# VectorE's order of work in the last expert's tail of an eight-core attention and expert-choice FFN layer

**Trace summary.** How to read it: one execution, slowest core, us unless ns; L and a number is a source line. 1 busy time by engine, 2 the same in 40 slices (tenths; PEclk the granted TensorE clock), 3 DMA queues, 4 the chain that set the end, 5 groups by cost and what they waited for, 6 DMA issues and landing times.

```text
span 1125.0 us, 13108 instructions; the slowest of 8 cores (1101.5 to 1125.0 us)
## 1 busy us (share of the span) xinstructions
PE 983.1 (87%) x4991; PEld 451.3 (40%) x4991; DVE 238.3 (21%) x632; ACT 277.7 (25%) x419; POOL 202.3 (18%) x244
## 2 busy tenths in 40 slices
PE   4873019999999999999999999999999999999364
PEld 2331014444444444444444444444444444444121
DVE  3577740100210021012101201120112011100481
ACT  1343004301330123013311331123112311231262
POOL 0163320200320031102020302030203020301001
PEclk9775559999999999999999999999999999999777
DMA  9989979999999999999999999999999999996962
GB/s 272 326 184 231 241 222 165 172 189 172 170 160 188 174 171 162 184 170 173 165 186 170 171 163 181 172 172 167 181 171 172 165 181 173 172 169 144 333 269 83
DMA packets 39244, 210.43 MB, mean 187 GB/s; under 512 B 4432, under 2 KB 4816, under 8 KB 22160
## 3 DMA queue, kind: packets, MB, share of 16 engines
q0 software_dynamic: 26432, 161.51, 83.9%
q1 hardware_dynamic: 12464, 47.92, 12.6%
q10 hardware_dynamic: 288, 0.17, 0.1%
HBM read 306.07 MB, written 37.75 MB: 306 GB/s over the span
## 4 chain that ended last, share of the span: by engine, by line
PE 76%; DMA 9%; another core or an unknown queue 4%; DVE 3%; POOL 2%; issue 2%; ACT 1%; SPq 0%; DVEq 0%; POOLq 0%; ACTq 0%
PE bank L710 35%; PE bank L733 34%; DMA x1acc<-ring 4%; PE bank L682 3%; DMA x1bf<-exT 2%; DMA cf_s<-cf 2%; DMA exT<-x1acc,idx 1%; PE bank L662 1%; PE bank L488 1%; POOL ring L423 1%; PE bank L494 1%; DVE half_st L1021 0%; DVE half_st L1022 0%; POOL x1acc L402 0%
## 5 line engine op out<-in xcount | busy, mean ns | idle before, releaser
L710 PE MATMUL bank<-exT,ring 128*128 128x512 bf16 x2048 | 447.4, 379 | 2.0 <-ACT exT L1170 1.5
L733 PE MATMUL bank<-ring,big 128*128 128x512 bf16 x1920 | 420.3, 379 | 0.0
L710 PEld LDWEIGHTS bank<-exT,ring 128*128 128x128 bf16 x2048 | 198.4, 98 | 242.0 <-issue 6.2
L733 PEld LDWEIGHTS bank<-ring,big 128*128 128x128 bf16 x1920 | 186.7, 98 | 219.9
L1181 ACT ACTIVATE big<-bank,b1f 128x512 bf16<-128x512 f32 x256 | 175.8, 687 | 320.1 <-PE bank L710 320.1
L379 POOL DMA_DIRECT2D ring<-w x128 | 73.9, 589 | 556.1 <-PE bank L733 328.4
L1170 ACT ACTIVATE exT<-bank 128x1024 bf16<-128x1024 bf16 x32 | 32.5, 1024 | 388.1 <-PE bank L662 388.1
L1015 DVE SCALAR_TENSOR_TENSOR outsb<-bank,G,outsb 128x512 f32<-128x512 f32 x56 | 42.1, 751 | 391.1 <-PE bank L733 391.1
L989 DVE CAST b2bc<-bank 128x512 bf16<-128x512 f32 x16 | 11.1, 692 | 271.2 <-PE bank L670 271.2
L387 POOL DMA_INDIRECT exg<-x1bf,idx x32 | 34.5, 1079 | 171.4 <-DVE idx L979 142.8
L682 PE MATMUL bank<-ring,big 128*128 128x512 bf16 x128 | 30.6, 405 | 27.7 <-DVE outsb L1036 27.7
(11 more groups left out here) (173 smaller groups left out, 364.2 us busy)
## 6 DMA issues: line engine op xcount, KB each, us to landing
ring<-w POOLq DMA_DIRECT2D x128, 1024.0 KB, 33.6
ring<-x1acc SPq DMA_DIRECT2D x16, 512.0 KB, 19.7
out<-ring SPq DMA_DIRECT2D x16, 512.0 KB, 3.4
big<-xT SPq DMA_DIRECT2D x3, 2048.0 KB, 15.5
ring<-x SPq DMA_DIRECT2D x3, 2048.0 KB, 21.6
x1acc<-ring SPq DMA_DIRECT2D x3, 2048.0 KB, 43.4
big<-xT SPq DMA_DIRECT2D x2, 1024.0 KB, 11.9
outsb<-x SPq DMA_DIRECT2D x1, 2048.0 KB, 23.9
```

What stands on the lines that cost most here:

```text
L710: mm = tensor.matmul(bank[kk % 2][:], slot[gi % RING][:, kt, 128 * jj:128 * (jj + 1)], exT2[e % 2][:, kt * KSEL:(kt + 1) * KSEL], start=(k ...
L733: mm = tensor.matmul(PS4[sN][:], h1T(8 * q + f)[:, 128 * sN:128 * (sN + 1)], slot[gi % RING][:, f, :], start=(q == 0 and f == 0), stop=(q ...
```

**Starting point.**

| | us |
|---|---|
| median of 3 runs | 1131.11 |
| lowest and highest | 1127.44 and 1292.15 |
| the profiled execution's own time | 1126.76 |
| its span (slowest core, core 1) | 1125.0 |
| spans of all cores | 1101.5 to 1125.0 |
| TensorE matmul busy | 983.1 (87%) |
| VectorE busy | 238.3 (21%) |
| ScalarE busy | 277.7 (25%) |

**Task.**

```python
x = layernorm(x + linear_attention(x))            # head size 64, causal sums
# expert choice: each of E=8 experts takes its K=512 best rows
Sm = swapaxes(softmax(x @ Wg.T), 1, 2)
G, I = top_k(Sm, 512)
ex = x[I]                                         # per expert 512 x 1024
h1 = gelu(ex @ W1 + b1)                           # 512 x 4096
out = G * (h1 @ W2 + b2)                          # 512 x 1024
new_x = zeros_like(x).at[I].add(out)
x = layernorm(x + new_x)
```

**Modification.**

`EARLY_CH`, the number of chunks whose shift is made before the first half's evicts, goes from 8 to 2 (with one chunk's statistics ahead of it: nine chunks' statistics before, three after). The second half's first two evicts, with their statistics (`fin_var`), move into the loop over the other chunks, after chunks 10 and 13; the other two come each behind the shift of the tile before.

```diff
-            EARLY_CH = 8
+            EARLY_CH = 2
             b2_copy(E - 1)
             vector.wait_ge(s_xsel, 16 * NS)
...
             stats2(0)
             for c in range(EARLY_CH):
                 stats2(c + 1)
                 shift_of(c)
             vector.wait_ge(s_b2v, NS * E)
             for i in range(NS):
                 last_half(0, i)
+            def fin_var(i):
+                sN = S_ORDER[1][i]
+                last_half(1, i)
+                vector.bn_aggr(fin_mv[:, sN, :], fin_st[:, sN, :]).then_inc(s_fvar, 1)
+
             for c in range(EARLY_CH, NCH):
                 if c + 1 < NCH:
                     stats2(c + 1)
                 shift_of(c)
-
-            def fin_var(i):
-                sN = S_ORDER[1][i]
-                last_half(1, i)
-                vector.bn_aggr(fin_mv[:, sN, :], fin_st[:, sN, :]).then_inc(s_fvar, 1)
-
-            fin_var(0)
-            for i in range(NS):
-                sN = S_ORDER[1][i]
-                if i + 1 < NS:
-                    fin_var(i + 1)
+                if c in (10, 13):
+                    fin_var((c - 10) // 3)
+
+            def fin_shift_of(i):
+                sN = S_ORDER[1][i]
                 vector.wait_ge(s_frstd, i + 1)
                 vector.scalar_tensor_tensor(fin_shift[:, sN:sN + 1], fin_mv[:, sN, 0:1], -1.0,
                                             fin_rstd[:, sN:sN + 1], ALU.mult,
                                             ALU.mult).then_inc(s_fshift, 1)
+
+            fin_shift_of(0)
+            fin_shift_of(1)
+            fin_var(2)
+            fin_shift_of(2)
+            fin_var(3)
+            fin_shift_of(3)
```

**Estimate beforehand.** The prediction saw TensorE idle in the tail, waiting for VectorE's evicts; releasing it 9.64 us earlier would leave 6.5 us at the end, behind VectorE's and ScalarE's final chain. 1131.1 less 6.5 was given as 1124.5 us, between 1117 and 1132.

**Outcome.** New time over old: 0.9956, so close to no change.

| | before | after |
|---|---|---|
| median of 9 runs, us | 1127.53 | 1122.48 |
| ratio, 95% interval | 1 | 0.9956 [0.9941, 0.9971] |
| profiled execution's own time, us | 1126.76 | 1124.73 |
| its span, us (slowest core) | 1125.0 (core 1) | 1122.9 (core 2) |

One of the nine runs before (1292.15 us) ran in a slower state and does not count in the ratio. The kernel became 0.44% faster: 0.0044 of 1127.53 is 5.0 us, and the interval reaches from 3.3 to 6.7 us. The two profiles are of different cores, and these did not reach the tail at the same time.

The account below looks back on a forecast made before the run.

Parts of the forecast that it names:

- The release: Tail, last expert's second product: six chunks' statistics put off start VectorE's evicts and TensorE's last 128 matmuls 9.64 us earlier.
- its stretch would keep its length: TensorE's last 128 matmuls in the tail still take 30.6 us, ending near 1099.4 rather than 1109.0.
- What is lost on the way: Tail: VectorE work is moved behind the evicts, not removed, so 6.5 us of the 9.6 remain at the end.
- the chunks' last shift: VectorE's last chunk shift in the tail comes at 1096.6 against 1093.0.
- the final chain: Four rows of final VectorE and ScalarE work behind ScalarE's last chunks, together some 9.3 us.
- The reason given for the loss: Tail: not all 9.6 us reaches the end, since VectorE's chunk work only moves behind the evicts; 6.5 us remain.
- the 3.6 us that are left: Two second-half evicts with statistics, about 1.8 us each, added before the chunks' last shift on VectorE.
- The way to the other side: Tail: stores, four scatters and the VectorE-ScalarE chain bunch, losing the 6.5 us and more: 1133 us; no separate chance given.

**Why the prediction was nearly right.**

The main cause of the measured gain is that TensorE starts its last 128 matmuls earlier, because VectorE evicts the first half before most of the chunk statistics. With that one edit alone, and VectorE's old order behind it, the kernel took 0.9922 of the time before [0.9893, 0.9952], and the last normalization ended 9.77 us earlier in the tail on the slowest core, 9.1 us between the medians of the eight cores. With the new order alone the time stayed (0.9990 [0.9973, 1.0007]).

- **The release.** Forecast was that the six chunks put off are worth 9.6 us to the evicts and to TensorE. In the trace the first evict came 9.56 us earlier (10.24 against 19.80 us after VectorE's first work on the gathered rows), and TensorE's start as well. That its stretch would keep its length held: 30.20 us after 30.61.
- **What is lost on the way.** Forecast was that the chunks' last shift comes 3.6 us later than before, that the final chain behind ScalarE's chunks takes 9.3 us, and that 6.5 us of the 9.6 remain at the end. Measured on the slowest cores: ScalarE's chunks end 3.76 us later, the chain takes 9.69 us (44.68 to 54.37), and 5.95 us remain; over all eight cores 4.6 to 5.95 us remain, because before the end followed TensorE's stretch, which differed from core to core. The timed gain is 5.0 us, between 3.3 and 6.7; the forecast lies near the upper bound.
- **What was luck.** The final chain was put together as 0.6 + 0.2 + 1.24 us for each of the first two tiles and 1.7 us of evict more for each of the last two. That sums to 11.6 us and not to the 9.3 that was carried on; with 11.6 only 4.2 us would have remained. The rows show why the whole evict does not count: VectorE evicts a tile while ScalarE normalizes the one before (L1036 at 1108.33, L1222 at 1108.46), and the last two tiles took 2.76 and 2.77 us, the first two 2.09 and 2.07. The time itself, 1124.5 us (1131.1 less 6.5 is 1124.6), came within 2.0 us of the measured 1122.48 because two errors were opposed: the base, a median of three runs, lay 3.6 us above that of nine (1127.53), and the gain was forecast 1.5 us too large.
- **The reason given for the loss.** This step failed, though its sum did not. The prediction said that not all reaches the end because the chunk work is only moved behind the evicts. In its sum the six moved chunks cancel (9.6 us earlier, 9.6 us more work), and the 3.6 us that are left are two evicts in the loop: the right term under the wrong reason. The moved chunks cost next to nothing: with the early evicts alone they stand behind the evicts too, ScalarE finishes them 41.32 us into the tail, nearly as before (40.92), and about all of the release reaches the end. What costs is the new order, 3.8 us at the end (54.37 against 50.55). An evict with its statistics after chunks 10 and 13 holds VectorE, and ScalarE stands still until the next chunk's statistics come, as its rows after show:

```profile
1093.40 0.29 ACT L1194 ACTIVATE lnv<-mv,cns 128x1 f32<-128x1 f32 x1 [1.57 <-DVE mv L1023]
...
1099.94 0.29 ACT L1194 ACTIVATE lnv<-mv,cns 128x1 f32<-128x1 f32 x1 [1.60 <-DVE mv L1023]
```

  Each shows a wait of 1.6 us of ScalarE for VectorE. With those two evicts taken out of the loop, and nothing else altered, the last normalization ended 2.47 us earlier (51.92 against 54.39). The rest of the loss, 1.37 us, is the closing order, in which these two kernels (51.92 and, with the early evicts alone, 50.55) still differ: the third and fourth evict stand one shift later, and that shift waits until ScalarE has normalized the tile before. In the changed kernel:

```profile
1105.45 0.16 DVE L1073 SCALAR_TENSOR_TENSOR e_sb<-e_sb 128x1 f32<-128x1 f32 x1 [1.92 <-ACT e_sb L1215]
1105.56 0.75 DVE L1036 SCALAR_TENSOR_TENSOR outsb<-bank,G,exg 128x512 f32<-128x512 f32 x1
...
1108.33 0.75 DVE L1036 SCALAR_TENSOR_TENSOR outsb<-bank,G,exg 128x512 f32<-128x512 f32 x1
1108.46 1.24 ACT L1222 ACTIVATE outsb<-outsb,e_sb 128x1024 f32<-128x1024 f32 x1 [0.36 <-DVE e_sb L1073]
```

  The Trainium skill, page "PSUM — Partial Sum Buffer", section "Engine vs sequencer instructions", says that the queues of ScalarE and VectorE are strictly first in, first out; these rows agree: the evict at 1105.56 starts only behind the shift, though its tile had lain ready since TensorE's end at 1103.00.
- **What bounds the end now.** The prediction had the final rows no longer waiting for TensorE. So it is: releasing TensorE 4.77 us later, with the rest of the change kept, left the last normalization at 54.36 us and the ratio at 0.9961 [0.9946, 0.9977].
- **The way to the other side.** Stores and scatters bunched behind the last chunk were to lose the gain. GpSimd's first scatter does wait for the last store now, but the last scatter waits for ScalarE (1.81 us), and the span's end follows the last normalization by 10.43 us after and 10.53 us before. It did not happen.

**What to carry to other kernels.**

Where two engines wait for the work of one in-order queue (here TensorE and ScalarE for VectorE's), put first what releases the engine with the longest remaining stretch: here 9.6 us of statistics put behind the evicts were worth about 9 us at the end (9.1 in the tail between the medians of eight cores, 8.9 timed). Then count the slack that this leaves: with the last tile ready 5.3 us before it was evicted in the changed kernel, 4.8 us of the early release bought nothing there, and work slipped in ahead of the engine that now ends last (ScalarE's chunks) cost most of its length (two evicts of 1.8 us each: 2.5 us at the end). An order that helps when one engine ends last (the new closing order, 1.2 us) can cost as much when another does (1.4 us).

**What the runs showed of the hardware.**

TensorE's clock, in a view of three stretches of the changed kernel, idle, first matmuls and later ones (stretch, then busy time and number of instructions by engine, granted clock, DMA share, GB/s):

```profile
1062.00:1072.80 10.80, 0.00 (x1) 0.04 (x2) 9.22 (x18) 4.93 (x9) 0.00 (x0) 0.50 0.79 321
1072.80:1077.80 5.00, 5.00 (x13) 1.78 (x14) 4.45 (x9) 0.79 (x3) 0.00 (x0) 0.51 0.00 0
1079.00:1103.00 24.00, 24.00 (x112) 10.68 (x109) 19.27 (x51) 19.62 (x37) 0.00 (x0) 1.00 0.67 272
```

While TensorE stood idle the granted clock was at half, 0.50, which is the lower of its two levels (1.2 GHz); the first 5.00 us of the matmuls still ran at 0.51, and from 1079 on they had 1.00 (2.4 GHz). Shortening the idle time from 27.73 to 15.59 us did not spare TensorE the slow start: the 128 matmuls took 30.61 and 30.20 us, where the same 128 matmuls took 27.79 on core 3 of the changed kernel, whose TensorE had waited 0.78 us for them and had a granted clock of 1.00 throughout. What the lower clock cost here is thus 2.4 and 2.8 us, and it differed from core to core. The Trainium skill, page "TensorE: Matmul & The Clock Gate", section "What's actually happening", gives the same two levels, the lower one for an idle engine; the rows agree.

The tail of the changed kernel repeats far better than the whole. From VectorE's first work on the gathered rows to the span's end it took 64.80 and 64.86 us on the slowest cores of two executions, and 64.80 to 64.93 us on all sixteen, while on the slowest cores that work began at 1058.10 and 1061.44; over the slowest cores of all traces here it began between 1054.15 and 1064.94. In the kernel before, whose end waits for TensorE, the tail took 69.43 to 70.85 us on the eight cores. Within one execution of the changed kernel the cores' spans lay between 1100.3 and 1122.9 us. Where that spread comes from was not traced; it lies ahead of the tail, and it is larger than the change.
